# Queries and keys of a two-layer attention kernel: from projection and transposes to a projection that comes out transposed

## What was changed

Queries and keys are now projected with the weights as the stationary operand, 128 output features at a time, so that they come out transposed; the 48 F32R products per sequence have 128 columns each. The rotary tables are transposed too. The sine product is no longer taken from a swapped view: it is written straight, and two DMAs per half swap its even and odd partitions into a new tile `rs`; GpSimd adds it to the cosine product and writes into `qT` and `kall`. The blocks' transposes and the copies after them are gone. The causal mask is added by matmuls of 64 rows, one in each half of the array. The low part of the normalised tokens is formed on GpSimd. The pipeline has one stage more, and the order of the tasks on all engines and their PSUM banks are new.

```diff
-LEAD = 3
+LEAD = 4
...
+        eyes_b = sb("eyes_b", [128, NSEG * SEG], BF16)
+        rs = sb("rs", [S, 2 * INNER])
...
@@ sync
+                if seq[1] is not None:
+                    sp.wait_ge(k0_rotated, done[2])
+                    for odd in range(2):
+                        sp.dma_start(rs[odd::2, 0 * BANK:2 * BANK], rb[1 - odd::2, 0 * BANK:2 * BANK]).then_inc(swapped0_in, 16)
...
+                if seq[2] is not None:
+                    sp.wait_ge(q1_rotated, done[3])
+                    for odd in range(2):
+                        sp.dma_start(rs[odd::2, 2 * BANK:4 * BANK], rb[1 - odd::2, 2 * BANK:4 * BANK]).then_inc(swapped1_in, 16)
@@ gpsimd
             def summed(name):
-                sl = columns(name)
-                return nc.gpsimd.tensor_tensor(ra[:, sl], ra[:, sl], rb[:, sl], ALU.add)
+                sl, pairs = place(name), slice(4 * int(name[1]), 4 * int(name[1]) + 4)
+                if name[0] == "q":
+                    return nc.gpsimd.tensor_tensor(qT[:, pairs, :].rearrange("p c i -> p (c i)"), ra[:, sl], rs[:, sl], ALU.add)
+                parts = (t[:, sl].rearrange("p (c s j) -> p c s j", c=4, s=NSEG) for t in (ra, rs))
+                return nc.gpsimd.tensor_tensor(kall[:, pairs, :, 0:SEG], *parts, ALU.add)
...
+                    pool.wait_ge(swapped0_in, done[2] * 32)
+                    summed("q0")
+                    summed("k0").then_inc(k0_summed, 1)
...
+                    nc.gpsimd.tensor_tensor(xnT_lo[:], xnT[:], xnT_hi[:].bitcast(F32), ALU.subtract).then_inc(xnT_lo_ready, 1)
@@ vector
             def rotary(name):
-                p = at(name).rearrange("n (h d) -> n h d", h=8)
-                V.tensor_tensor(ra[:, sl].rearrange("n (h d) -> n h d", h=8), p,
-                                rope[:, 0, :].unsqueeze(1).broadcast_to([S, 8, DH]), ALU.mult)
-                p = at(name).rearrange("n (h e t) -> n h e t", h=8, t=2)[:, :, :, ::-1]
...
+                p = at(name).rearrange("p (c i) -> p c i", c=4)
+                for n, dst in enumerate((ra, rb)):
+                    last = V.tensor_tensor(dst[:, place(name)].rearrange("p (c i) -> p c i", c=4), p,
+                                           rope[:, n, :].unsqueeze(1).broadcast_to([128, 4, S]), ALU.mult)
+                return last
@@ tensor
+            def project_turned(name):
+                lo = INNER * "qk".index(name[0]) + BANK * int(name[1])
+                for n in range(4):
+                    dst, w = at(name)[:, S * n:S * (n + 1)], slice(lo + 128 * n, lo + 128 * (n + 1))
+                    mm(dst, wqkv_hi[:, w], xnT_hi[:], stop=False)
+                    mm(dst, wqkv_hi[:, w], xnT_lo[:], start=False, stop=False)
+                    last = mm(dst, wqkv_lo[:, w], xnT_hi[:], start=False)
+                return last
...
-            def turn(name):
-                lo = columns(name).start
-                for n in range(4):
-                    last = nc.tensor.transpose(at(f"{name}T")[:, 128 * n:128 * (n + 1)], ra[:, lo + 128 * n:lo + 128 * (n + 1)], ident[:])
-                return last
-
             def maxima(half):
-                for t in (2 * half, 2 * half + 1):
-                    p = at(f"max{t}")[:, 0:4 * KEYS].rearrange("i (n k) -> i n k", n=4)
-                    mm(p[:, :, 0:SEG], ident_b[:], causal_b[:].unsqueeze(1).broadcast_to([128, 4, SEG]), stop=False)
+                for h in range(2):
+                    p = at(f"max{2 * half + h}")[:, 0:4 * KEYS].rearrange("i (n k) -> i n k", n=4)
+                    part = slice(SEG * h, SEG * (h + 1))
+                    mm(p[:, :, 0:SEG], eyes_b[part, :],
+                       causal_b[part, :].unsqueeze(1).broadcast_to([SEG, 4, SEG]), stop=False)
...
-                    project("q1").then_inc(q1_filled, 1)
...
-                    turn("k1").then_inc(k1T_filled, 1)
...
+                    project_turned("k1").then_inc(k1_filled, 1)
...
+                    project_turned("q1").then_inc(q1_filled, 1)
```

More of the change, by code:

```diff
@@ L131, in build @@
         y_keep = sb("y_keep", [S, D])
+        xnT = sb("xnT", [D, S])
         xnT_hi, xnT_lo = sb("xnT_hi", [D, S], F32R), sb("xnT_lo", [D, S], F32R)
@@ L195, in build @@
         c0_ready = sem("c0_ready")
+        centred_ready = sem("centred_ready")
         down_filled = sem("down_filled")
@@ L220, in build @@
         mean_ready = sem("mean_ready")
+        memk_ready = sem("memk_ready")
         memv_in = sem("memv_in")
@@ L267, in build @@
         score3_filled = sem("score3_filled")
[L268 removed]
+        scores01_done = sem("scores01_done")
         shift_filled = sem("shift_filled")
@@ L272, in build @@
         stacks_in = sem("stacks_in")
+        swapped0_in = sem("swapped0_in")
+        swapped1_in = sem("swapped1_in")
         tanh_step = sem("tanh_step")
+        v0_filled = sem("v0_filled")
         v0_kept = sem("v0_kept")
@@ L286, in build @@
         xnT_lo_ready = sem("xnT_lo_ready")
+        xnT_ready = sem("xnT_ready")
         xn_ready = sem("xn_ready")
@@ L304, in build @@
         tasks = (
[L305 to L308, removed]
+            ("pv3", 4, 0, (o3_ready,)),
+            ("pv0", 1, 0, (o0_ready,)),
+            ("v1", 0, 1, (v1_kept,)),
             ("oT1", 7, 0, (oT1_ready,)),
-            ("pv", 4, 2, (c0_ready,)),
+            ("qkv", 5, 4, (rests_ready,)),
             ("oT0", 6, 0, (oT0_ready,)),
-            ("k0", 2, 1, (k0_rotated,)),
@@ L338, in build @@
[L338 to L343, removed]
+            ("out", 7, 0, (x1_ready,)),
+            ("max2", 3, 1, (max2_ready,)),
+            ("max3", 5, 1, (max3_ready,)),
+            ("c0T", 0, 3, (c0T_ready,)),
+            ("v0", 1, 1, (v0_kept,)),
+            ("max0", 0, 1, (max0_ready,)),
@@ new lines, in build @@
+            ("max1", 4, 1, (max1_ready,)),
+            ("score2", 2, 1, (probs2_ready,)),
+            ("score3", 5, 1, (probs3_ready,)),
+            ("hnT", 7, 0, (hnT_ready,)),
+            ("wo", 0, 3, (r_ready,)),
+            ("xnT", 4, 2, (xnT_ready,)),
+            ("gate", 7, 0, (gate_ready,)),
+            ("shift", 0, 1, (shift_ready,)),
+            ("lin", 6, 0, (sT_ready,)),
+            ("k1", 0, 2, (k1_rotated,)),
+            ("q1", 3, 2, (q1_rotated,)),
+            ("score0", 4, 1, (probs0_ready,)),
@@ L344, in build @@
+            ("score1", 2, 1, (probs1_ready,)),
+            ("xs2", 5, 4, (z2_masked,)),
+            ("xs3", 1, 4, (z3_masked,)),
+            ("xs0", 0, 4, (z0_masked,)),
+            ("xs1", 3, 4, (z1_masked,)),
+            ("down", 7, 0, (out_ready,)),
+            ("q0", 2, 2, (q0_rotated,)),
+            ("k0", 1, 2, (k0_rotated,)),
+            ("pv2", 0, 1, (o2_ready,)),
+            ("pv1", 3, 1, (o1_ready,)),
+            ("pv", 2, 4, (c0_ready,)),
         )
@@ L374, in build, with place @@
         chunk = [slice(HALF * k // CHUNKS, HALF * (k + 1) // CHUNKS) for k in range(CHUNKS)]
-        def columns(name):
-            lo = INNER * (name[0] == "k") + BANK * int(name[1])
-            return slice(lo, lo + BANK)
+        def place(name):
+            n = QK.index(name)
+            return slice(BANK * n, BANK * (n + 1))
         block = ctx.enter_context(nc.Block())
@@ L507, in body @@
                         nc.gpsimd.tensor_tensor(pool_st[:, 1:2], pool_st[:, 0:1], nhalf[0:B, :], ALU.pow).then_inc(setup_pool, 1)
+                    pool.wait_ge(xnT_hi_ready, done[3])
+                    nc.gpsimd.tensor_tensor(xnT_lo[:], xnT[:], xnT_hi[:].bitcast(F32), ALU.subtract).then_inc(xnT_lo_ready, 1)
+                if seq[0] is not None:
+                    nc.gpsimd.tensor_tensor(x1b[:], x1[:], b2_rep[:], ALU.add)
+                if seq[3] is not None:
+                    pool.wait_ge(var0_ready, done[4])
+                    nc.gpsimd.tensor_tensor(st0[:, 3:4], st0[:, 2:3], nhalf[:], ALU.pow).then_inc(rstd0_ready, 1)
+                if seq[4] is not None:
+                    pool.wait_ge(inputs_in, done[5] * 32)
+                    nc.gpsimd.tensor_tensor(xb[:], x_sb[:], bo_rep[:], ALU.add).then_inc(xb_ready, 1)
                 if seq[0] is not None:
@@ L512, in body @@
                     nc.gpsimd.tensor_tensor(ug[:], ug[:], half_gate[:], ALU.add).then_inc(silu_ready, 1)
[L513 to L522, removed]
+                if seq[4] is not None:
+                    pool.wait_ge(z1_masked, done[5])
+                    passed(pool, pool_passed)
+                    clamped(1).then_inc(z1_clamped, 1)
+                    pool.wait_ge(z0_masked, done[5])
                     passed(pool, pool_passed)
                     clamped(0).then_inc(z0_clamped, 1)
[L525 to L528, removed]
+                if seq[2] is not None:
+                    pool.wait_ge(swapped1_in, done[3] * 32)
+                    summed("q1")
+                if seq[4] is not None:
+                    pool.wait_ge(z2_masked, done[5])
                     passed(pool, pool_passed)
                     clamped(2).then_inc(z2_clamped, 1)
```

(251 more changed lines are left out.)

260 lines of the change are left out of this document (51 added, 209 removed).

## What the kernel has to compute

```python
xn = rms_norm(x, attn_norm_w)
q, k, v = jnp.split(xn @ to_qkv_w, 3, axis=-1)      # 128 -> 3 x 1024
q, k, v = (split_heads(q), split_heads(k), split_heads(v))
def rope(t):
    z = t.reshape(t.shape[:-1] + (-1, 2))
    rh = jnp.stack([-z[..., 1], z[..., 0]], axis=-1).reshape(t.shape)
    return t * cos + rh * sin
q, k = (rope(q), rope(k))
mask = causal & seg | (ki < P)
scores = jnp.einsum('bhid,bhjd->bhij', q, kf) * DH ** (-0.5)
scores = jnp.where(mask[None, None], scores, -1e+30)
probs = jax.nn.softmax(scores, axis=-1)
```

## Baseline

| what | value |
| --- | --- |
| median of 3 runs | 1549.63 us (1548.22 to 1550.11) |
| profiled execution's own time | 1562.19 us |
| its span | 1560.4 us |
| one turn of the pipeline, L1058 to the next L1058 in the chain (802.02 to 825.03 us) | 23.0 us |
| mean granted TensorE clock | 0.991 |

### Profiler output for the unedited kernel

How to read it: one execution, slowest core, us unless ns; L and a number is a source line. 1 busy time by engine, 2 the same in 40 slices (tenths; PEclk the granted TensorE clock), 3 DMA queues, 4 the chain that set the end, 5 groups by cost and what they waited for, 6 DMA issues and landing times.

```text
span 1560.4 us, 55381 instructions
## 1 busy us (share of the span) xinstructions
PE 1505.2 (96%) x21539; PEld 1287.2 (82%) x21539; DVE 1146.1 (73%) x3215; ACT 821.7 (53%) x1933; POOL 803.4 (51%) x1105
## 2 busy tenths in 40 slices
PE   1799999999999999999999999999999999999997
PEld 1578888888888888888888888888888888888886
DVE  3357778778777777777877877777787787777774
ACT  1235555555555555555555555555555555555553
POOL 2335455555555545555555554554555555555452
PEclk9979999999999999999999999999999999999998
DMA  7111111111111111111111111111111111111100
GB/s 201 35 36 39 41 40 39 39 40 42 35 40 46 35 43 41 39 39 40 39 39 40 44 34 41 45 37 41 40 39 39 40 42 36 40 46 33 42 23 7
DMA packets 138909, 65.91 MB, mean 42 GB/s; under 512 B 65461, under 2 KB 137674, under 8 KB 138762
## 3 DMA queue, kind: packets, MB, share of 16 engines
q1 hardware_dynamic: 138890, 65.64, 16.1%
HBM read 40.97 MB, written 24.61 MB: 42 GB/s over the span
## 4 chain that ended last, share of the span: by engine, by line
PE 95%; SPq 2%; DMA 1%; DVE 1%; ACT 0%; issue 0%; POOL 0%; POOLq 0%; ACTq 0%; DVEq 0%
PE psum L941 11%; PE psum L954 9%; PE psum L914 9%; PE psum L1020 8%; PE psum L920 7%; PE psum L968 6%; PE psum L901 6%; PE psum L902 6%; PE psum L903 6%; PE psum L907 5%; PE psum L961 4%; PE psum L947 4%; PE psum L1116 4%; PE psum L932 2%; PE psum L926 2%; PE psum L1058 1%
## 5 line engine op out<-in xcount | busy, mean ns | idle before, releaser
L484 POOL TENSOR_TENSOR ra<-ra,rb 128x512 f32<-128x512 f32 x256 | 319.6, 1283 | 41.0 <-DVE rb L715 41.0
L488 POOL TENSOR_SCALAR z<-z 77x512 f32<-77x512 f32 x256 | 156.9, 613 | 318.3 <-DVE z L719 318.3
L597 ACT ACTIVATE z<-z 77x512 f32<-77x512 f32 x256 | 153.9, 625 | 130.7 <-POOL z L488 130.7
L719 DVE TENSOR_TENSOR z<-psum,wT 77x512 f32<-77x512 f32 x256 | 174.2, 682 | 52.0 <-PE psum L907 32.6
L712 DVE TENSOR_TENSOR ra<-psum,rope 128x512 f32<-128x512 f32 x256 | 174.5, 682 | 5.6 <-PE psum L903 5.6
L941 PE MATMUL psum<-qT,kall 64*81 64x64 f32 x4096 | 176.1, 236 | 0.0
L715 DVE TENSOR_TENSOR rb<-psum,rope 128x512 f32<-128x512 f32 x256 | 173.7, 678 | 0.0
L901 PE MATMUL psum<-wqkv_hi,xnT_hi 128*128 128x512 f32 x384 | 170.8, 445 | 0.0
L941 PEld LDWEIGHTS psum<-qT,kall 64*81 64x81 f32 x4096 | 158.4, 148 | 14.1 <-issue 9.7
L954 PEld LDWEIGHTS psum<-vall,probs 81*64 81x64 f32 x4096 | 131.3, 139 | 33.7 <-issue 25.9
L551 ACT ACTIVATE vall<-psum 64x512 f32<-64x512 f32 x256 | 150.5, 588 | 8.0
(11 more groups left out here) (134 smaller groups left out, 2941.5 us busy)
## 6 DMA issues: line engine op xcount, KB each, us to landing
q_stack<-q_dram SPq DMA_DIRECT2D x256, 48.0 KB
seq_in<-in SPq DMA_DIRECT2D x64, 166.5 KB
q_dram<-q_parts SPq DMA_DIRECT2D x64, 128.0 KB, 1.9
k_stack<-k_dram SPq DMA_DIRECT2D x64, 115.5 KB
k_dram<-k_parts SPq DMA_DIRECT2D x64, 77.0 KB, 2.2
q_dram<-q_parts SPq DMA_DIRECT2D x64, 64.0 KB, 1.7
out<-out_sb SPq DMA_DIRECT2D x64, 64.0 KB, 1.6
maskT<-in SPq DMA_DIRECT2D x64, 38.5 KB
```

What stands on the lines that cost most here:

```text
L484: return nc.gpsimd.tensor_tensor(ra[:, sl], ra[:, sl], rb[:, sl], ALU.add)
L719: return V.tensor_tensor(z0[:, 4 * t:4 * t + 4, :], at(f"xs{t}")[0:S2, :].rearrange("k (h q) -> k h q", h=4), wT[:].unsqueeze(1).broadcast ...
```

## Forecast, written ahead of the run

The prediction took TensorE, busy 96% of the span, as the bound. Its terms, +2.6 - 1.75 - 0.15 = +0.7 us per sequence, made about +43 us over 64, plus a few us of filling: 1595 us, between 1450 and 1640.

## On the chip

Run time went up by 4.5%.

The changed kernel took 1619.93 us (1619.89 to 1620.23, 3 runs) against 1549.63 us: 1.0449 times as long, with a 95% interval of 1.0426 to 1.0472, or 70.3 us more.

A forecast was written before the change was run, and what follows sets the result against it.

The forecast's parts named there:

- The bound: Whole kernel: TensorE, busy 96% of the span with 95% of the chain, sets the end; no idle time to fill.
- The price of a narrow product: Query and key projection on TensorE: 48 products at 0.112 us, 5.4 us per sequence, 2.6 us more than before.
- The rival: Narrow products: F32R loads hide like bf16 ones, 0.056 us each, 48 cost 2.7 us; about 1435 us; chance of faster 0.35.
- What is taken away: TensorE path: sixteen query and key transposes removed, about 1.75 us per sequence; masks in array halves save 0.15 us.
- The sum per sequence: TensorE per sequence: +2.6 - 1.75 - 0.15 = +0.7 us, about +43 us over 64.
- The step that failed: Pipeline filling: the fourth stage of lead was to add only a few us.
- "No gain" from the new order and few stalls: Beside TensorE: DMA swaps, GpSimd sums and new order, with deeper lead, bring few stalls and no gain.

## Afterwards

### Why the prediction was right in direction and short by 25 us

The kernel was forecast at 1595 us, between 1450 and 1640 us, slower with a chance of 0.60; it took 1619.93 us, 70.3 us more than before. Two causes make up the loss. About 38 us come from the exchange on TensorE: narrow F32R products whose pace is set by their weight loads cost 2.47 us per sequence more than the wide ones, and the transposes and shorter masks give back 1.87 us of it. About 30 us (25 to 32 us, by the runs at half the work and by the traces) are spent once, in the filling of the pipeline; the trace puts them down to the added stage, and no run changes that stage alone.

**The bound.** TensorE was named as the limit, with nothing to gain from idle time. It stayed so. With the wide products put back into the changed kernel, without transposes but with its DMA swaps and new order, the time fell from 1619.93 to 1484.31 us and a turn from 23.61 to 21.36 us.

**The price of a narrow product.** It was forecast at 0.112 us from f32 matmuls with weights of the same size, and at 5.4 us for 48; measured were 0.11 us and 5.27 us, against 2.80 us for the wide ones. The reason given was the load of 128 weight columns. Two runs show it: with 64 instead of 128 streamed columns in two products of three, three products still took 0.33 us; with 64 instead of 128 weight columns, such a product took 0.06 us, and the kernel 1517.23 us. The Trainium skill, "TensorE: Matmul & The Clock Gate", section "LDWEIGHTS (loading the stationary operand)", says that a load takes its number of columns over 1.2, in ns, which is an estimate of 107 ns for 128 columns and 53 ns for 64. By that rule, the trace agrees in the pace: 0.11 and 0.06 us from product to product. The records of the single loads are longer, 192 and 138 ns.

**The rival.** That F32R loads hide as the bf16 ones do, at 0.056 us per product, would have made the kernel about 115 us faster. Those bf16 products have weights of 81 columns, not 128, so they are not the same case. The rival did not come about: an F32R load shows 192 ns like an f32 one, and 0.11 us from product to product.

**What is taken away.** The transposes gave back their 1.75 us. The masks were to save 0.15 us by overlapping in two halves of the array. They do overlap: two masks of 64 rows span 0.28 us together, two of 128 rows 0.39 us. The four took 0.22 + 0.34 = 0.56 us before, not somewhat over 0.4 us as the forecast had it. On the chain they save 0.12 us: the second pair takes 0.22 us in place of 0.34 us, and the first takes 0.22 us as before, as it starts at 811.63 us, 0.20 us behind the start of the product ahead of it. The sum per sequence was forecast at +0.7 us; 5.27 - 2.80 - 1.75 - 0.12 gives +0.60 us, which is the difference of the turns, 23.61 against 23.01 us. That it fits so closely is in part luck: with the wide products put back a turn was 2.25 us shorter, not 2.47 us, and that turn lay 1.65 us below the one before the change, not 1.87 us. The two misses cancel.

**The step that failed** is the sentence that a fourth stage of lead "adds a few us of filling". It added 25 to 32 us. At 32 sequences instead of 64 the two kernels took 817.97 and 865.6 us, so 47.6 of the 70.3 us are already there at half the work. A partial turn in the filling is not short because it holds little work: it is a chain of latencies. In the changed kernel the second sequence's products, their 2.05 us store to DRAM, the loads back, the mask, clamp and exponential all stand ahead of the first sequence's norm, and a product of the setup that started at 53.04 us starts at 70.12 us.

**"No gain" from the new order and few stalls** was half true. Against the kernel before it gains nothing. But with the narrow products alone, in the old order and without the added stage, the kernel took 1682.61 us: the transposes had covered the time in which VectorE frees a PSUM bank, and TensorE waited 0.99 us per sequence in their place. The whole change (new order, banks and stage together) avoids that wait and pays a smaller one, 14.6 us in all over 64 sequences, for ScalarE's copy `hnT`.

### What to carry to other kernels

Count the weight loads, not only the streamed columns: to cut a wide F32R product into blocks whose weights are as wide as their stream nearly doubles its cost on TensorE (5.27 us against 2.80 us), and 16 transposes saved did not pay for 36 loads more. Before adding a stage to a software pipeline, follow the first turns of the filling as a chain of waits: with 64 turns, 30 us spent once weigh as much as 0.5 us in each. And work that is taken from the limiting engine may have been covering another engine's latency; look at what stands behind it for a wait that then comes into view.

### What was not expected of the hardware

F32R weights of 128 columns load like f32 ones (192 ns shown, 0.11 us from product to product), not like bf16 ones of 128 columns, the masks' (97 ns):

```profile
L926 PEld LDWEIGHTS psum<-causal_b,ident_b 128*128 128x128 bf16 x44 | 3.6, 97 | 4.2 <-issue 4.0
```

The Trainium skill, "TensorE: Matmul & The Clock Gate", section "Weight-path perf modes — Fast Weight Load (FWL) and DoubleRow", says that fast loads are on with 128 weights whose type is not FP32; the F32R loads of this trace, which the profile lists as f32, show none. And two bf16 matmuls of 64 rows each, in the two halves of the array and in different PSUM banks, do run at the same time: with 256 streamed columns each they span 0.28 us together. Of the two pairs per sequence only one made the chain shorter.
